# Half of the attention probabilities of six images turned by DMA through DRAM as 16-bit planes, and the group statistics turned on VectorE

## The chip, the cores and the metric

The kernel runs on all 8 cores of one Trainium2 chip. Each core works on 4 of the 32 images by itself; nothing passes between the cores. The metric is the device time of the slowest core in microseconds (us), the median of several runs. A core has five engines with a queue each: TensorE (PE), VectorE (DVE), ScalarE (ACT), GpSimd (POOL) and SyncE (SP), which here only issues transfers.

## What is computed

Two attention blocks, one behind the other, on images of 128 channels and 32 x 32 positions. The blocks differ in the number of groups (32, then 8).

```
x_norm = group_norm(x, gamma, beta)                 # groups of 4 or of 16 channels
x_r = x_norm.reshape(b, c, h * w).transpose(0, 2, 1)
q = x_r @ Wq.T + bq; k = x_r @ Wk.T + bk; v = x_r @ Wv.T + bv
sim = einsum('bnc,bmc->bnm', q, k) * c ** (-0.5)    # 1024 x 1024 for each image
attn = softmax(sim, axis=-1)
out = einsum('bnm,bmc->bnc', attn, v)
out = (out @ Wo.T + bo).transpose(0, 2, 1).reshape(b, c, h, w)
return x + out
```

## The kernel before

**Precision.** Matrix products run on numbers that are split into a high and a low part (`hn_split`, `g`, `v`, `probs_t`, each a pair HIGH, LOW), and every product is three: high with high, high with low, low with high. ScalarE makes the high part, VectorE then subtracts it from the original (which lies in PSUM) for the low part.

**Steps and slots.** A core has 8 "works": 4 images through block one, then the same 4 through block two. Work `a` has its scores in step `a`; there is one more step, the tail. A step has 8 slots, one for each tile of 128 queries. In a slot TensorE makes `scores` (tile against all 1024 keys, into one of two PSUM buffers), eight transposes of 128 x 128 of divided probabilities (a "turn": 4 query tiles times 256 keys, L785, into the one buffer `ps_trans`), `products` of the turn before it (values times turned probabilities, into `ps_out`), and a part of the projection of the next work ("q0", "q1" with three products each, "v0", "v1", "v2" with one small product for each tile). A work has 8 turns: quarters 0 to 3 are of query tiles 0 to 3, quarters 4 to 7 of tiles 4 to 7.

**Around TensorE.** VectorE takes the row maxima of a score tile (L1027), ScalarE its exponentials with their sum (L562), VectorE the reciprocal of the sum (L1035), and ScalarE (L569) or GpSimd (L432) divides. For a turn ScalarE copies the high part (L549, two halves of 512) and VectorE subtracts for the low part (L1043, two halves). For a projection ScalarE makes the high part (L540 for "q", L534 for "v") and VectorE the low part (L1017, L999). VectorE adds the finished output to the image (L1057) and takes the statistics (L923, L930); two single-column products on TensorE (`average`, L685) average them over the channels of a group; GpSimd makes the reciprocal root and normalises (L440, L458).

**Order.** Everything is written out by hand: each engine executes its instructions in the order of the code, and semaphores are waited for with constants. In a slot VectorE's order is reciprocal of the tile before, output, low part of the projection, maxima, low part of the turn; ScalarE's is high part of the projection, division, high part of the turn, exponentials. The names that the change touches are `AT_END` (which projection part stands at which slot's end), `ACT_DIVIDES` (which tiles ScalarE divides in which slot), `transposes`, `products`, `high_probs`, `low_probs`, the statistics, and SP's list of transfers.

Of the kernel before, what the change touches and what calls it, by code (L numbers as in the profile page):

```python
# [19 lines left out]
F32R = mybir.dt.float32r  # L20
ACT = mybir.ActivationFunctionType
# [12 lines left out]
BN = 6  # L34
HIGH, LOW = 0, 1
# [4 lines left out]
ACT_DIVIDES = {0: 7, 1: 0, 4: 2, 6: 4, 7: 6}  # L40


def by_act(a):

    return (7,) if a == 0 else tuple(ACT_DIVIDES.values())


def by_pool(a):

    return tuple(tile for tile in range(TILES) if tile not in by_act(a))  # L50


# [11 lines left out]
              "v0"), (1, "q0"), (1, "v1"), (1, "v2"), (2, "mean"), (1, "q1"))  # L64
BEHIND_SCORES = {}
# [4 lines left out]
BEHIND_TRANSPOSES = {}  # L70
# [18 lines left out]
for _f in range(2, STEPS):  # L89
    if _f > 2:  # L90
        AT_END[_f - 1, 1] = (_f, "mean")
    BEHIND_TRANSPOSES[_f - 1, 2 + late(_f - 1)] = (_f, "var")
    AT_END[_f - 1, 5] = (_f, "q0")
    AT_END[_f - 1, 6] = (_f, "v0")
    AT_END[_f - 1, 7] = (_f, "q1")
    AT_END[_f, 0] = (_f, "v1")
    BEHIND_SCORES[_f, 1] = (_f, "v2")


def front_order():  # L100

    order = [(0, "mean"), (0, "var")] + list(IN_OPENING)
    for a in range(1, STEPS):
        for slot in range(TILES):
            order += [at[a, slot] for at in (BEHIND_SCORES, BEHIND_TRANSPOSES, AT_END) if (a, slot) in at]
    return order
# [7 lines left out]
Work = namedtuple("Work", "block source to ready stored")  # L114


def two_blocks(nc, x, weights, vectors, out):
    ctx = ExitStack()
    with ctx:
# [26 lines left out]
        between = [sb(f"between{i}", [P, N]) for i in range(IMAGES)]  # L146
        result = sb("result", [P, N])
# [8 lines left out]
        probs_t = [split(f"probs_t{i}", [P, N]) for i in (0, 1)]  # L156
        neg_max = [sb(f"neg_max{i}", [P, TILES]) for i in (0, 1)]
# [4 lines left out]
        mean_var = sb("mean_var", [P, 2])  # L162
        neg_mean = sb("neg_mean", [P, 1])
# [42 lines left out]

        pv_done = sem("pv_done")
# [4 lines left out]
        rstd_ready = sem("rstd_ready")  # L212
        norm_ready = sem("norm_ready")
# [11 lines left out]
        STATS, NORM = 6, 2  # L225
        SETUP_PE, SETUP_ACT, SETUP_DVE = 2, 2, 5

        def wait(eng, semaphore, value):

            if value > 0:  # L230
                eng.wait_ge(semaphore, value)

# [67 lines left out]
        def turn(a, slot):  # L300

            return TILES * a + slot - 6

        def transposed(slot):

            return (0, slot + 2, True) if slot < 2 else (1, slot - 2, True) if slot < 6 else (0, slot - 6, False)

        def first(m):

            second_half = first_image_second_half_loaded if m == 0 else image_loaded[m]  # L310
            return Work(0, image[m], between[m], [(image_loaded[m], 16), (second_half, 16)], None)

        def second(m):

            return Work(1, between[m], result, [(out_done, 2 * m + 1), (out_done, 2 * m + 2)], 16 * m)

        def pipeline(opening, step):


            works = [None, *map(first, range(IMAGES)), *map(second, range(IMAGES)), None, None]  # L320
            opening(*works[1:4])
            for a in range(1, STEPS + 1):
                step(a, a % 2, *works[a:a + 3])

        def has_transposes(slot, before, now):

            return (before is not None or slot >= 6) and (now is not None or slot < 6)

        def has_products(slot, before, now):

            return (before is not None or slot >= 7) and (now is not None or slot < 7)

        def trans_banks(slot, now):

            return [ps_trans, *ps_scores][slot % 3] if now is None else ps_trans

        def made_before(a, slot):

            item = AT_END.get((a, slot - 1) if slot else (a - 1, TILES - 1))
            return item if item and item[1] != "mean" else None  # L340
# [12 lines left out]
        def act_divides(slot, a, parity, before, now):  # L353

            tile = ACT_DIVIDES.get(slot)
# [845 lines left out]
```

## Time and profile before

| | |
|---|---|
| median of 3 timed runs | 282.95 us (282.91 to 283.07) |
| the profiled execution | 285.02 us, span of its slowest core 283.2 us |
| spans of the cores | 280.0 to 283.2 us |
| mean granted TensorE clock, dies 0 and 1 | 0.999 and 0.989 |
| TensorE busy | 277.1 us, 98% of the span |
| VectorE, ScalarE, GpSimd busy | 221.2, 210.1 and 71.6 us |

The span runs from the first to the last instruction of the core; the profiled execution's own time has 1.8 us around it. Busy times are unions, so an instruction whose end overlaps the next one's start is not counted twice; a mean per instruction does hold that overlap, and the distance between two starts tells better what an instruction costs in a full queue. Idle time of an engine costs nothing while another one sets the pace.

### The profile page before, as it was taken

To read this page: it belongs to the slowest core of one execution; us is meant where nothing else is said; L and a number is where in the kernel's file an instruction comes from. 1 tells how busy PE (TensorE), PEld (TensorE's weight loads), DVE (VectorE), ACT (ScalarE), POOL (GpSimd) and SP (SyncE) were. 2 spreads that over 40 slices of the span, in tenths; PEclk is the share of its full clock that TensorE was granted. 3 is DMA by queue.
4 is the path that set the end of the run, shared out by engine and by line. 5 is a ranking of instruction groups with operands and counts; after the bars stand their busy time and mean duration, and the time that the engine had idled before them with its cause. 6 is when DMAs were issued, how large, how long until landed. Compare 5 with 4: busy or idle time off the path is not lost.

```text
span 283.2 us, 4390 instructions; the slowest of 8 cores (280.0 to 283.2 us)
## 1 busy us (share of the span) xinstructions
PE 277.1 (98%) x1553; PEld 236.1 (83%) x1553; DVE 221.2 (78%) x487; ACT 210.1 (74%) x352; POOL 71.6 (25%) x82
## 2 busy tenths in 40 slices
PE   7999999999999999999999999999999999999994
PEld 7978888888888888888888888888888888888882
DVE  2799877688897779878797888977798786977662
ACT  1458766888769886788769887698867887679741
POOL 3539500640045100640036100451006400111000
PEclk9998889999999999999999999999999999999999
DMA  6700000000000000000000000001000010000100
GB/s 172 199 1 2 0 2 1 0 2 0 1 3 0 0 0 2 0 1 2 1 0 2 0 0 2 0 0 46 33 0 2 0 74 0 2 0 2 75 37 37
DMA packets 2181, 5.00 MB, mean 18 GB/s; under 512 B 368, under 2 KB 880, under 8 KB 2160
## 3 DMA queue, kind: packets, MB, share of 16 engines
q1 hardware_dynamic: 2160, 4.73, 5.3%
q8 instruction: 12, 0.20, 0.3%
q14 instruction: 9, 0.07, 0.1%
HBM read 2.63 MB, written 2.10 MB: 17 GB/s over the span
## 4 chain that ended last, share of the span: by engine, by line
PE 95%; DVE 2%; POOL 0%; issue 0%; POOLq 0%; DVEq 0%
PE ps_trans L785 19%; PE ps_out L671 11%; PE ps_out L673 11%; PE ps_out L672 10%; PE ps_scores L755 10%; PE ps_scores L756 10%; PE ps_scores L758 10%; PE ps_front L716 5%; PE ps_scores L644 2%; PE ps_scores L785 1%; PE ps_front L672 1%; PE ps_front L673 1%; PE ps_front L671 1%; PE ps_front L685 1%; PE ps_out L716 1%
## 5 line engine op out<-in xcount | busy, mean ns | idle before, releaser
L549 ACT ACTIVATE probs_t_high<-ps_trans 128x512 fp32r<-128x512 f32 x120 | 65.2, 596 | 32.0 <-PE ps_trans L785 29.5
L1027 DVE CUSTOM_DVE_ANT_0 ps_scores<-ps_scores,row_term 128x1024 f32<-128x1024 f32 x62 | 76.1, 1228 | 10.5 <-PE ps_scores L758 9.5
L1043 DVE TENSOR_TENSOR probs_t_low<-ps_trans,probs_t_high 128x512 fp32r<-128x512 f32 x120 | 77.1, 683 | 8.2 <-ACT probs_t_high L549 7.3
L562 ACT ACTIVATE probs<-ps_scores,neg_max 128x1024 f32<-128x1024 f32 x62 | 69.5, 1120 | 3.3 <-DVE neg_max L1027 3.3
L785 PE MATMUL ps_trans<-identity,probs 128*128 128x128 f32 x480 | 62.7, 274 | 0.0
L785 PEld LDWEIGHTS ps_trans<-identity,probs 128*128 128x128 f32 x480 | 56.2, 141 | 7.3 <-issue 0.2
L671 PE MATMUL ps_out<-probs_t_high,v_high 128*128 128x512 f32 x128 | 55.9, 437 | 0.0
L673 PE MATMUL ps_out<-probs_t_high,v_low 128*128 128x512 f32 x128 | 50.5, 394 | 0.0
L672 PE MATMUL ps_out<-probs_t_low,v_high 128*128 128x512 f32 x128 | 50.4, 393 | 0.0
L755 PE MATMUL ps_scores<-hn_s_high,g_high 128*128 128x512 f32 x122 | 50.3, 412 | 0.0
L756 PE MATMUL ps_scores<-hn_s_low,g_high 128*128 128x512 f32 x122 | 48.3, 396 | 0.0
L432 POOL TENSOR_SCALAR probs<-probs,inv_sum 128x1024 f32<-128x1024 f32 x28 | 31.4, 1125 | 49.5 <-DVE inv_sum L1035 49.5
L569 ACT ACTIVATE probs<-probs,inv_sum 128x1024 f32<-128x1024 f32 x36 | 41.3, 1147 | 0.5 <-DVE inv_sum L1035 0.5
L758 PE MATMUL ps_scores<-hn_s_high,g_low 128*128 128x512 f32 x122 | 38.2, 395 | 0.0
L426 POOL TENSOR_TENSOR rstd<-var_eps,minus_half 128x1 f32<-128x1 f32 x8 | 4.5, 556 | 117.5 <-DVE var_eps L953 117.5
L673 PEld LDWEIGHTS ps_out<-probs_t_high,v_low 128*128 128x128 f32 x128 | 24.1, 188 | 5.7
L758 PEld LDWEIGHTS ps_scores<-hn_s_high,g_low 128*128 128x128 f32 x122 | 23.3, 191 | 5.2
L671 PEld LDWEIGHTS ps_out<-probs_t_high,v_high 128*128 128x128 f32 x128 | 24.3, 190 | 3.7 <-DVE probs_t_low L1043 0.5
L672 PEld LDWEIGHTS ps_out<-probs_t_low,v_high 128*128 128x128 f32 x128 | 24.4, 191 | 2.9
L756 PEld LDWEIGHTS ps_scores<-hn_s_low,g_high 128*128 128x128 f32 x122 | 23.3, 191 | 4.2
L755 PEld LDWEIGHTS ps_scores<-hn_s_high,g_high 128*128 128x128 f32 x122 | 23.3, 191 | 4.1
L458 POOL TENSOR_TENSOR hn_s_low<-hn,hn_s_high 128x512 fp32r<-128x512 f32 x15 | 19.6, 1305 | 14.9 <-ACT hn_s_high L518 14.7
(133 smaller groups left out, 283.2 us busy)
## 6 DMA issues: line engine op xcount, KB each, us to landing
image<-in_x SPq DMA_DIRECT2D x3, 512.0 KB, 8.3
out<-result SPq DMA_DIRECT2D x3, 512.0 KB, 2.9
image<-in_x SPq DMA_DIRECT2D x2, 256.0 KB, 3.2
w_raw<-in_weights SPq DMA_DIRECT2D x4, 128.0 KB, 4.6
out<-result SPq DMA_DIRECT2D x2, 256.0 KB, 2.4
column<-in_vectors SPq DMA_DIRECT2D x1, 6.0 KB, 3.5
```

What stands on the lines that cost most here:

```text
L549: act.activation(probs_t[slot % 2][HIGH][:, part], trans_banks(slot, now)[:, part], ACT.Copy) \
L562: act.activation(probs[parity][:, tile, :], scores_banks(a, tile)[:, :], ACT.Exp, scale=-1.0, bias=neg_max[parity][:, tile:tile + 1], accu ...
L569: act.activation(probs[parity][:, tile, :], probs[parity][:, tile, :], ACT.Copy, scale=inv_sum[parity][:, tile:tile + 1]).then_inc(act_div ...
L671: pe.matmul(ps, stationary[HIGH], moving[HIGH], start=start, stop=False)
L672: pe.matmul(ps, stationary[HIGH], moving[LOW], start=False, stop=False)
L673: return pe.matmul(ps, stationary[LOW], moving[HIGH], start=False, stop=stop)
L755: pe.matmul(ps, queries[HIGH], hn_split[parity][HIGH][:, keys], start=True, stop=False)
L756: pe.matmul(ps, queries[HIGH], hn_split[parity][LOW][:, keys], start=False, stop=False)
L758: mm = pe.matmul(ps, queries[LOW], hn_split[parity][HIGH][:, keys], start=False, stop=True)
L785: mm = pe.transpose(trans_banks(slot, now)[:, at:at + P], probs[parity][:, 4 * half + j, key:key + P], identity[:, :])
L1027: dve.tensor_tensor_reduce(out=banks[:, :], in0=banks[:, :], in1=row_term[parity][:, tile:tile + 1].broadcast_to([P, N]), scale=-1.0, scal ...
L1043: dve.tensor_tensor(low_part[:, part], trans_banks(slot, now)[:, part], high_part[:, part].bitcast(F32), ALU.subtract).then_inc(trans_empt ...
```

## The change

From work 2 on (`MOVED_FROM`) the turns 0 to 3 of each work leave TensorE. GpSimd, which now divides six of the eight tiles, copies each divided tile of 0 to 3 into two planes of 16 bits (`halves`: the low 16 bits of all numbers, then the high 16 bits). SP writes the planes to DRAM (512 KB) and fetches them with a transposing DMA into `moved`, where low and high halves of each number lie beside each other again. ScalarE's high part (`high_moved`) and VectorE's low part (`low_moved`) of such a turn are one instruction of 1024 columns each, from SBUF. Turns 4 to 7 stay as they were. Every turn and every product stands one slot later than before, and all products of a work stand in the next step. The group statistics of works 2 to 7 are turned by VectorE in blocks of 32 x 32, summed along the group, and finished by GpSimd's small instructions; the single-column products go. The sums are written over the image itself, so `between` and `result` go, and stores read the image.

```diff
+MOVED_FROM = 2
+MOVED = TILES // 2
+ACT_DIVIDES = {0: {}, 1: {4: 2, 6: 4, 7: 6, 8: 7}}
+STEADY_ACT_DIVIDES = {5: 4, 6: 5}
...
-    AT_END[_f - 1, 5] = (_f, "q0")
-    AT_END[_f - 1, 6] = (_f, "v0")
-    AT_END[_f - 1, 7] = (_f, "q1")
-    AT_END[_f, 0] = (_f, "v1")
-    BEHIND_SCORES[_f, 1] = (_f, "v2")
+    AT_END[_f - 1, 6] = (_f, "q0")
+    AT_END[_f - 1, 7] = (_f, "v0")
+    AT_END[_f, 0] = (_f, "q1")
+    AT_END[_f, 1] = (_f, "v1")
+    AT_END[_f, 2] = (_f, "v2")
...
+            def write_halves(b, tile):
+                n = moved_tile(b, tile)
+                sp.wait_ge(halves_ready, n + 1)
+                sp.dma_start(planes[n], halves[n % 2][:, :, :]).then_inc(halves_written[n % 2], 16)
+            def fetch_transposed(b, tile):
+                n = moved_tile(b, tile)
+                sp.wait_ge(halves_written[n % 2], 16 * (n // 2 + 1))
+                if tile == 0 and b > MOVED_FROM:
+                    sp.wait_ge(trans_emptied, 2 * turn(b - 1, 3) + 2)
+                sp.dma_start_transpose(moved[:, :, tile * P:(tile + 1) * P].bitcast(U16),
+                                       planes[n].rearrange("p h k -> (p h) k")).then_inc(moved_ready, 16)
+            for b in range(MOVED_FROM, STEPS):
+                if b >= IMAGES + 2:
+                    store(b - IMAGES - 2)
+                write_halves(b, 0)
+                for tile in range(1, MOVED):
+                    write_halves(b, tile)
+                    fetch_transposed(b, tile - 1)
+                fetch_transposed(b, MOVED - 1)
...
+            def halve(b, tile):
+                n = moved_tile(b, tile)
+                pool.wait_ge(pool_divided, divided(tile + 1, b)[1])
+                wait(pool, halves_written[n % 2], 16 * (n // 2))
+                pool.tensor_copy(halves[n % 2][:, :, :], probs[b % 2][:, tile, :].bitcast(U16)
+                                 .rearrange("p (k h) -> p h k", h=2)).then_inc(halves_ready, 1)
...
+            def high_moved(b, quarter):
+                wait(act, pv_done, turn(b, quarter) - 1)
+                act.wait_ge(moved_ready, 16 * moved_tile(b, MOVED))
+                act.activation(probs_t[quarter % 2][HIGH][:, :],
+                               moved[:, 2 * quarter:2 * quarter + 2, :].rearrange("p t q -> p (t q)"), ACT.Copy) \
+                    .then_inc(trans_high, 2)
...
+                    ahead = turn_in(a, slot) if now else (a - 1, slot + 3)
+                    if ahead and ahead[1] < TILES and (now or ahead[1] >= 4) and not is_moved(*ahead):
+                        transposes(*ahead)
+                    if product_in(a, slot):
+                        products(*product_in(a, slot))
...
+            def low_moved(b, quarter):
+                high_part, low_part = probs_t[quarter % 2]
+                dve.wait_ge(trans_high, 2 * turn(b, quarter) + 2)
+                dve.tensor_tensor(low_part[:, :], moved[:, 2 * quarter:2 * quarter + 2, :].rearrange("p t q -> p (t q)"),
+                                  high_part[:, :].bitcast(F32), ALU.subtract).then_inc(trans_emptied, 2)
```

How the order moves is seen best in the queues. First TensorE, the end of slot 7 of a middle step before (transposes, products, projection part "q1"), from the last two score products on:

```order
L758 MATMUL ps_scores<-hn_s_high,g_low 128x512 x2
L785 MATMUL ps_trans<-identity,probs 128x128 x8
L671 MATMUL ps_out<-probs_t_high,v_high 128x512
L672 MATMUL ps_out<-probs_t_low,v_high 128x512
L673 MATMUL ps_out<-probs_t_high,v_low 128x512
L671 MATMUL ps_out<-probs_t_high,v_high 128x512
L672 MATMUL ps_out<-probs_t_low,v_high 128x512
L673 MATMUL ps_out<-probs_t_high,v_low 128x512
L671 MATMUL ps_front<-hn_s_high,g_t_high 128x512
L672 MATMUL ps_front<-hn_s_low,g_t_high 128x512
L673 MATMUL ps_front<-hn_s_high,g_t_low 128x512
```

And the same piece in slot 0 of a middle step of the changed kernel, where "q1" stands now:

```order
L926 MATMUL ps_scores<-hn_s_high,g_low 128x512 x2
L839 MATMUL ps_out<-probs_t_high,v_high 128x512
L840 MATMUL ps_out<-probs_t_low,v_high 128x512
L841 MATMUL ps_out<-probs_t_high,v_low 128x512
L839 MATMUL ps_out<-probs_t_high,v_high 128x512
L840 MATMUL ps_out<-probs_t_low,v_high 128x512
L841 MATMUL ps_out<-probs_t_high,v_low 128x512
L839 MATMUL ps_front<-hn_s_high,g_t_high 128x512
L840 MATMUL ps_front<-hn_s_low,g_t_high 128x512
L841 MATMUL ps_front<-hn_s_high,g_t_low 128x512
```

The eight transposes are gone from slots 7, 0, 1 and 2, and products follow scores directly. Next VectorE, slot 7 of a middle step before (reciprocal, output, low "v0", maxima with their accumulator read, low part of the turn):

```order
L1035 RECIPROCAL inv_sum<-row_sum 128x1 [waits exp_done]
L1057 SCALAR_TENSOR_TENSOR between<-ps_out,b_out,image 128x512 [waits pv_done]
L990 TENSOR_SCALAR row_term<-ps_front,r_bias 128x3 [waits front_high]
L999 TENSOR_TENSOR v_low<-ps_front,v_high 128x384 [waits front_high]
L1027 ISA ps_scores,neg_max<-ps_scores,row_term 128x1024 [waits row_term_ready,scores_ready]
L1027 ISA neg_max 128x1
L1043 TENSOR_TENSOR probs_t_low<-ps_trans,probs_t_high 128x512 [waits trans_high] x2
```

And slot 7 of the changed kernel, up to the reciprocal with which slot 0 begins:

```order
L1215 RECIPROCAL inv_sum<-row_sum 128x1 [waits exp_done]
L1197 SCALAR_TENSOR_TENSOR g_low<-ps_front,g_bias,g_high 128x512 [waits front_high]
L1207 ISA ps_scores,neg_max<-ps_scores,row_term 128x1024 [waits row_term_ready,scores_ready]
L1207 ISA neg_max 128x1
L1245 SCALAR_TENSOR_TENSOR image<-ps_out,b_out,image 128x512 [waits pv_done]
L1230 TENSOR_TENSOR probs_t_low<-moved,probs_t_high 128x1024 [waits trans_high]
L1097 BN_AGGR gather<-bn 128x2 [waits stats_chain]
L1099 STREAM_TRANSPOSE gathered<-gather 128x64 [waits stats_chain]
L1102 TENSOR_REDUCE group_sum<-gathered 128x2 [waits statistics_gathered]
L1215 RECIPROCAL inv_sum<-row_sum 128x1 [waits exp_done]
```

The output has moved behind the maxima, the low part of the turn is one instruction on SBUF data, and three statistics instructions follow it. Last GpSimd, all of a middle step before:

```order
L426 TENSOR_TENSOR rstd<-var_eps,minus_half 128x1 [waits stats_chain]
L432 TENSOR_SCALAR probs<-probs,inv_sum 128x1024 [waits inv_sum_ready]
L440 TENSOR_SCALAR hn<-between,gain,shift 128x512 [waits norm_ready] x2
L458 TENSOR_TENSOR hn_s_low<-hn,hn_s_high 128x512 [waits hn_high_ready,hn_ready]
L432 TENSOR_SCALAR probs<-probs,inv_sum 128x1024 [waits inv_sum_ready]
L458 TENSOR_TENSOR hn_s_low<-hn,hn_s_high 128x512 [waits hn_high_ready,hn_ready]
L432 TENSOR_SCALAR probs<-probs,inv_sum 128x1024 [waits inv_sum_ready]
```

And a middle step of the changed kernel behind four small statistics instructions (the first two divisions are of tile 7 of the step before and of tile 0):

```order
L551 TENSOR_SCALAR gather_back<-group_spread_sum 128x32 [waits group_spread_sums_ready]
L563 TENSOR_SCALAR probs<-probs,inv_sum 128x1024 [waits inv_sum_ready] x2
L573 COPY halves<-probs 128x2048 [waits halves_written0,pool_divided]
L557 TENSOR_TENSOR rstd<-scattered,minus_half 128x1 [waits terms_scattered]
L563 TENSOR_SCALAR probs<-probs,inv_sum 128x1024 [waits inv_sum_ready]
L573 COPY halves<-probs 128x2048 [waits halves_written1,pool_divided]
L563 TENSOR_SCALAR probs<-probs,inv_sum 128x1024 [waits inv_sum_ready]
L573 COPY halves<-probs 128x2048 [waits halves_written0,pool_divided]
L563 TENSOR_SCALAR probs<-probs,inv_sum 128x1024 [waits inv_sum_ready]
L573 COPY halves<-probs 128x2048 [waits halves_written1,pool_divided]
L580 TENSOR_SCALAR hn<-image,gain,shift 128x512 [waits norm_ready] x2
L598 TENSOR_TENSOR hn_s_low<-hn,hn_s_high 128x512 [waits hn_high_ready,hn_ready] x2
```

GpSimd has four more divisions and four copies in a step, and the normalisation stands behind them.

## Rows read from the trace of the kernel before

**Rows 1.** The page's busy times of the engines.
```profile
PE 277.1 (98%) x1553; PEld 236.1 (83%) x1553; DVE 221.2 (78%) x487; ACT 210.1 (74%) x352; POOL 71.6 (25%) x82
```
**Rows 2.** The page's chain that ended last: by engine, by line.
```profile
PE 95%; DVE 2%; POOL 0%; issue 0%; POOLq 0%; DVEq 0%
PE ps_trans L785 19%; PE ps_out L671 11%; PE ps_out L673 11%; PE ps_out L672 10%; PE ps_scores L755 10%; PE ps_scores L756 10%; PE ps_scores L758 10%; PE ps_front L716 5%; PE ps_scores L644 2%; PE ps_scores L785 1%; PE ps_front L672 1%; PE ps_front L673 1%; PE ps_front L671 1%; PE ps_front L685 1%; PE ps_out L716 1%
```
**Rows 3.** Windows of 33 us: stretch, length, busy us of each engine.
```profile
94.50:127.50 33.00, 32.97 (x188) 27.97 (x187) 27.19 (x60) 26.59 (x45) 7.96 (x8) 1.00 0.00 1
...
160.50:193.50 33.00, 32.97 (x188) 27.95 (x187) 27.27 (x60) 26.61 (x45) 7.96 (x8) 1.00 0.00 0
```
**Rows 4.** The chain in order of time, one slot: start us, us, what.
```profile
134.38 0.23 PE ps_scores L755
...
135.75 0.87 PE ps_trans L785 x8
136.62 0.24 PE ps_out L671
...
138.01 0.67 PE ps_front L716 x6
138.68 0.23 PE ps_scores L755
```
**Rows 5.** Timeline of two stretches: start us, us, engine, line, operation.
```profile
134.42 0.69 ACT L540 ACTIVATE g_high<-ps_front,g_bias 128x512 fp32r<-128x512 f32 x1 [0.29 <-PE ps_front L673]
...
135.15 0.75 DVE L1017 SCALAR_TENSOR_TENSOR g_low<-ps_front,g_bias,g_high 128x512 fp32r<-128x512 f32 x1 [0.82 <-ACT g_high L540]
...
135.81 1.22 DVE L1027 CUSTOM_DVE_ANT_0 ps_scores<-ps_scores,row_term 128x1024 f32<-128x1024 f32 x1
...
138.72 0.49 ACT L534 ACTIVATE v_high<-ps_front 128x384 fp32r<-128x384 f32 x1 [0.26 <-PE ps_front L716]
...
139.25 0.22 DVE L990 TENSOR_SCALAR row_term<-ps_front,r_bias 128x3 f32<-128x3 f32 x1 [0.59 <-ACT v_high L534]
...
139.85 1.27 DVE L923 BATCH_NORM_STATS2 bn<-between 128x6 f32<-128x512 f32 x2
...
141.81 1.22 DVE L1027 CUSTOM_DVE_ANT_0 ps_scores<-ps_scores,row_term 128x1024 f32<-128x1024 f32 x1
...
142.87 0.28 PE L685 MATMUL ps_front<-mean_var,averager 128*128 128x1 f32 x2
...
142.95 1.28 DVE L1043 TENSOR_TENSOR probs_t_low<-ps_trans,probs_t_high 128x512 fp32r<-128x512 f32 x2
143.00 0.48 PE L755 MATMUL ps_scores<-hn_s_high,g_high 128*128 128x512 f32 x1
...
144.14 0.19 ACT L562 ACTIVATION_READ_ACCUMULATOR probs<-ps_scores,neg_max 128x1 f32 x1
...
144.47 0.16 DVE L1035 RECIPROCAL inv_sum<-row_sum 128x1 f32<-128x1 f32 x1
```
**Rows 6.** Timeline of the opening, GpSimd and VectorE at the same time.
```profile
10.42 1.01 POOL L446 TENSOR_SCALAR hn_s_high<-image,gain,shift 128x512 fp32r<-128x512 f32 x1
...
11.01 0.82 DVE L977 TENSOR_TENSOR hn_s_low<-hn,hn_s_high 128x384 fp32r<-128x384 f32 x1
```
**Rows 7.** VectorE's groups by form: busy us, mean ns of one.
```profile
L999 DVE TENSOR_TENSOR v_low<-ps_front,v_high 128x384 fp32r<-128x384 f32 x13 | 7.1, 547 | 0.0
```
**Rows 8.** GpSimd's groups by form.
```profile
L432 POOL TENSOR_SCALAR probs<-probs,inv_sum 128x1024 f32<-128x1024 f32 x28 | 31.3, 1122 | 49.6 <-DVE inv_sum L1035 49.6
L458 POOL TENSOR_TENSOR hn_s_low<-hn,hn_s_high 128x512 fp32r<-128x512 f32 x15 | 19.6, 1305 | 14.9 <-ACT hn_s_high L518 14.7
...
L440 POOL TENSOR_SCALAR hn<-image,gain,shift 128x512 f32<-128x512 f32 x7 | 5.4, 774 | 2.7 <-DVE shift L964 2.7
```
**Rows 9.** The page's transfers: operation, count, KB each, us to landing.
```profile
image<-in_x SPq DMA_DIRECT2D x3, 512.0 KB, 8.3
out<-result SPq DMA_DIRECT2D x3, 512.0 KB, 2.9
```

More of the change, by code:

```diff
@@ L20 @@
 F32R = mybir.dt.float32r
+U16 = mybir.dt.uint16
 ACT = mybir.ActivationFunctionType
@@ L104, in front_order @@
         for slot in range(TILES):
-            order += [at[a, slot] for at in (BEHIND_SCORES, BEHIND_TRANSPOSES, AT_END) if (a, slot) in at]
+            order += [AT_END[a, slot]] if (a, slot) in AT_END else []
     return order
@@ L156, in two_blocks @@
         probs_t = [split(f"probs_t{i}", [P, N]) for i in (0, 1)]
+        planes = nc.dram_tensor("planes", [MOVED * (STEPS - MOVED_FROM), P, 2, N], U16, kind="Internal").ap()
+        halves = [sb(f"halves{i}", [P, 2, N], U16) for i in (0, 1)]
+        moved = sb("moved", [P, TILES, HALF])
         neg_max = [sb(f"neg_max{i}", [P, TILES]) for i in (0, 1)]
@@ L351, in setup_score_ready, with act_divides @@
             return SETUP_PE * l + (1 if l == 0 else SETUP_PE)
-        def act_divides(slot, a, parity, before, now):
-            tile = ACT_DIVIDES.get(slot)
-            if a == 0 or tile is None or (before if tile >= slot else now) is None:
-                return None
-            return (8 * a + tile - 8, 1 - parity, tile) if tile >= slot else (8 * a + tile, parity, tile)
+        def act_divides(a, slot):
+            for b, at in ((a, slot), (a - 1, slot + TILES)):
+                if 0 < b < STEPS and at in act_divides_of(b):
+                    tile = act_divides_of(b)[at]
+                    return TILES * b + tile, b % 2, tile
+            return None
         def divided(tiles, a):
@@ L492, in step @@
                         low_hn(a + 1, 0)
+                        low_hn(a + 1, 1)
+                if a == 1:
+                    first_, second, third = by_pool(a)
+                    statistics()
+                    divide(8 * a + first_, parity, first_)
+                    reciprocal_of_scattered(a + 1)
+                    normalised(a + 1, after.source, 0)
+                    normalised(a + 1, after.source, 1)
                     divide(8 * a + second, parity, second)
-                    if after:
-                        low_hn(a + 1, 1)
+                    low_hn(a + 1, 0)
+                    low_hn(a + 1, 1)
                     divide(8 * a + third, parity, third)
+                    return
+                statistics()
+                if a > 2:
+                    divide(8 * a - 1, 1 - parity, 7)
+                if now:
+                    for tile in range(MOVED):
+                        divide(8 * a + tile, parity, tile)
+                        halve(a, tile)
+                        if after and tile == 0:
+                            reciprocal_of_scattered(a + 1)
+                    normalise()
+                    divide(8 * a + 6, parity, 6)
             pipeline(opening, step)
@@ L1141, in step @@
                         reciprocals(8 * a + slot - 1, of, last)
-                    if before and slot in (3, 7):
-                        output(slot // 4, a - 1, before)
+                    if a == 1 and slot in (3, 7):
+                        output(slot // 4, 0)
+                    if a > 1 and slot == 4:
+                        output(0, a - 1)
                     if made_before(a, slot):
```

382 lines of the change are left out of this document (224 added, 158 removed).

## The prediction

> **What bounds the kernel now.** I read the page's first row first: TensorE is busy for 277.1 of 283.2 us, VectorE 78%, ScalarE 74%, GpSimd 25% [rows 1]. The chain that ended last agrees: 95% of it is TensorE, and 19% of it is the transposes of L785 [rows 2]. The windows then show a period: one step (one image's attention, eight slots) takes 33.0 us, three times over, with 32.97 us of TensorE in it, 27.2 to 27.3 of VectorE and 26.6 of ScalarE [rows 3]. So time taken from TensorE is time gained only until VectorE and ScalarE, or what they hand to each other, set the pace; at present they trail it by under 6 us a step. The chain in order of time gives TensorE's prices: scores of a tile 1.37 us (134.38 to 135.75), eight transposes 0.87, the products of a turn 1.39 (136.62 to 138.01), a "v" piece 0.67 [rows 4]. A "q" projection is three products of 0.23 each, like the scores' first, so 0.69.
>
> **What the change removes.** Six images times four turns: 24 groups of eight transposes at 0.87 are 20.9 us [rows 4]. The averages of six images, two each, go too: 12 at 0.14 (from 142.87, where one starts, to the next scores at 143.00) are 1.7 us [rows 5]. Together 22.6 us, all on the path; TensorE's own need falls from 33.0 to 33.0 - 4 x 0.87 - 2 x 0.14 = 29.2 us a step. ScalarE divides 18 tiles instead of 36 (1, 5 and six times 2), so it gets room and no ScalarE bound appears.
>
> **What it adds, and where.** A moved turn has no transposes, so slots 7, 0, 1 and 2 shrink from 3.63 to 2.76 us plus their projection, and three things get close there.
>
> (a) *The hand-over between ScalarE and VectorE.* A slot's high and low projection parts stand ahead of its maxima, and the high part stands behind the exponentials of the tile before. From rows: maxima start 141.81, exponentials end 144.33, so 2.52 us; then ScalarE's high "q" to VectorE's low part 0.73 (134.42 to 135.15) and 0.66 more to the maxima (135.81), together 3.91 us from maxima to maxima; for a "v" piece 0.53 + 0.60 (138.72, 139.25, 139.85), 3.65; for the short piece I take 3.37, 0.14 less on either side. TensorE alone would take 3.44 to 3.46 in these slots. Today's slot with its transposes is 4.3 (134.38 to 138.68) and covers it [rows 4].
>
> (b) *VectorE's own work in slot 7.* Behind the maxima stand the output (as long as the low "q" part, 0.66, and it waits for this slot's products), the low part of the moved turn, the statistics and, in slot 0, the "v" piece. The moved low part is one instruction of 1024 columns on SBUF data; no row has one, so I take the two halves of today, 1.20 us (142.95 to 144.15) [rows 5]. Three small statistics instructions, each waiting for the one ahead, I put at 0.6, from the 0.22 of a row of three columns [rows 5].
>
> (c) *The port.* At 10.42 GpSimd starts an instruction of 1.01 us; at 11.01 VectorE starts a subtraction of two SBUF operands, 384 columns, and takes 0.82 us, where the same form with one operand in PSUM takes 0.547 [rows 6, 7]. A wait until 11.43, where GpSimd ends, and 0.4 for the columns fits. The moved low part is such an instruction, and its partners are now GpSimd's division (1.12) and the copy into planes [rows 8]. The copy has no row either. 2048 elements at the division's 1.1 ns are 2.25 us, which I take, since both read one tensor; at the subtraction's 2.55 ns (1305 for 512) they are 5.2 us; the lower end is the division's 1.12, if elements of 16 bits go twice as fast. The Trainium skill (SBUF — State Buffer, Who interferes with whom) says that a VectorE instruction with two SBUF inputs and a GpSimd instruction that reads SBUF lock each other out for the whole instruction; by that rule the wait is up to the whole copy, and the trace's row agrees as far as one row can.
>
> Walked through, in us from the end of slot 6's scores. Maxima of tile 7 start at 4.5 (TensorE sets that), the output at 5.9, the moved part ends 7.7, statistics 8.3, maxima of tile 0 at 9.0 (hand-over alone: 8.2). Moved part of slot 0 ends 11.4, maxima of tile 1 at 12.9. GpSimd: division 7 until 12.5 (behind the statistics and the port), division 0 until 13.6, copy 0 until 15.85. The moved part of slot 1 wants 14.25, gets 15.85, ends 17.0; maxima of tile 2 at 17.7. Copy 1 ends 20.5, so the moved part of slot 2 runs until 21.65; maxima of tile 3 at 22.5. TensorE reaches slot 4's products at 25.4, and its work up to there is 22.6: a stall of 2.8 us a step. Without the port the same walk gives 0.85.
>
> (d) *The way through DRAM.* Turn 0 needs all four tiles. Its loop: ScalarE's high part at 3.8, reciprocal of tile 3 at 22.5 + 2.66 = 25.2 (141.81 to 144.47 for the 2.66 [rows 5]), division and copy with their waits 3.6, then the write W and the transposing read F, then the high part again: 25.0 + W + F. That is hidden while W + F is at most 7.0. For W the stores say 2.9 (512 KB) [rows 9]; the read of the tile before runs beside it, so 3.0 to 4. For F no transposing transfer is in the trace. Below: the lone store, 2.9. Above: the image loads, 512 KB in 8.3 us with others queued [rows 9]. A lone read is nearer to the lone store, and transposing writes small pieces: I take 4.0, and W + F = 7.0, just hidden. The Trainium skill (Advanced Engine Details and Errata, X-Bar Transpose) has transposing transfers as fast as plain ones; DMA: Bandwidth & Descriptors (Latency and other measured facts) has 261 GB/s for a non-contiguous one, 2.0 us for 512 KB beside the fixed part. By the first F would be 2.9, by the second about 4; no row here shows one.
>
> GpSimd: seven divisions, four copies, and the normalisation (2 x 0.77 + 2 x 1.3) are 7.9 + 9.0 + 4.1 = 21 us of 32, today 8.0 [rows 3, 8]; the next image's low part is done at about 32.7 against TensorE's need at 34.3, so 1.6 us are left there.
>
> The stores from the image buffer, the removed buffers and the shift of every turn by one slot cost nothing: the stores start as soon as their sum is made, and TensorE's total is unchanged. In the tail turn 0 of the last image has neither scores nor a projection in front: products could start at 5.7 and their operand is there at 7.85, 2.1 us, and 0.5 for what follows.
>
> **The sum.** Steps 3 to 7 stall 5 x 2.8 = 14.0, the tail 2.6: 16.6 against 22.6 saved, so -6.0 us. The profiled execution took 285.0 (span 283.2, 1.8 around it), the median of the timed runs 282.95, 0.7% below it; the difference applies to both: 279.0 there, **277.0 us** as median. I call a difference within 0.2% (0.6 us) none, as that is about what a measurement of this kernel tells apart.
>
> **The rivals.**
> 1. *Transposing reads are slow.* The four reads of each image lie in one queue, and the last one is on the loop (d). From W + F = 7.0 on each us costs six times: at 8.0 (F = 5.0) the gain is gone, at F = 8.3 it is 277 + 6 x 4.3 = 303 us. For it: the loads' 8.3 and that write and read share the engines; against it: the lone store's 2.9. ScalarE would sit in front of the high part in slot 7.
> 2. *The port costs nothing and the reads are short.* The stall is 0.85: 282.95 - 22.6 + 5 x 0.85 + 2.6 = 267 us. For it: only one row shows the port, and the copy may be shorter than 2.25.
> 3. *GpSimd becomes the bound.* At 5.2 us a copy, copy 3 ends at 12.5 + 4 x 6.35 = 37.9 instead of 28.6 (25.2 and 3.4), and every step waits 9.3 us longer: 277 + 6 x 9.3 = 333 us. It decides from about 3.3 us a copy, where a tile takes longer than its slot.
> 4. *Nothing comes of it*: W + F within 0.1 us of 8.0, or hand-overs of 1 us a step that I missed.
>
> **How the numbers follow.** Forecast (271 to 281.5) 0.40, rival 2 (264 to 271) 0.18, rival 1 0.30, rival 3 0.06, rival 4 0.06. Faster 0.40 + 0.18 = 0.58, same 0.06, slower 0.36. The range runs from rival 2's 266 up into rival 1, to F = 7.5 (277 + 6 x 3.5 = 298); beyond lie a part of rival 1 (0.09), rival 3 and a little below 266. The forecast's own range is 271 to 281.5.
>
> **What would show it.** The window of a step: 32 us (33 today), TensorE busy about 29. L950 with 320 transposes instead of 512. TensorE idle before the products of slots 1 to 3, released by VectorE's moved low part; that part at 1.2 us when GpSimd is idle and 2 to 3 in slots 1 and 2. The copies at 2.25 us, transposing reads landing in 4. The prediction is wrong if ScalarE's high part in slot 7 waits for a DMA (rival 1), if the copies are over 3.3 us (rival 3), or if the moved parts never exceed 1.2 (rival 2).

## The result and the profile after

The changed kernel takes 290.5 us (median of 5 runs, 288.4 to 296.8) against 282.9 us (282.5 to 283.1) on the same chip: the ratio is 1.024, with a 95% interval of 1.021 to 1.027. It is slower by 2.4%, where 277.0 us and faster were forecast; 290.5 lies inside the range of 266 to 298. (Executions in which one die has a lower granted clock take longer and are left out of the ratios; the profiled one is of that kind, 0.979 on die 0 against 0.991, so what follows was read on core 3 of die 0 and again on core 5 of die 1.)

The page's busy times and its chain, by engine and by line, to be held against [rows 1, 2]:

```profile
PE 259.8 (90%) x1337; PEld 213.5 (74%) x1337; DVE 232.3 (81%) x463; ACT 189.2 (66%) x310; POOL 151.3 (53%) x155
...
PE 26%; DMA 23%; DVE 19%; POOL 9%; issue 9%; ACT 7%; SPq 6%; POOLq 0%; DVEq 0%; ACTq 0%
```

TensorE lost 17.3 us of busy time and 216 matmuls (192 transposes and 24 others), as the change says. But the chain, 95% TensorE before, is now 26% TensorE and 23% DMA: a transfer is on the path, and no engine is the bound. The groups of the moved part and the transfers:

```profile
L1230 DVE TENSOR_TENSOR probs_t_low<-moved,probs_t_high 128x1024 fp32r<-128x1024 f32 x24 | 43.4, 1808 | 16.7 <-ACT probs_t_high L718 16.7
...
L573 POOL COPY halves<-probs 128x2048 uint16<-128x2048 uint16 x24 | 45.3, 1889 | 1.5
L718 ACT ACTIVATE probs_t_high<-moved 128x1024 fp32r<-128x1024 f32 x24 | 25.3, 1055 | 26.9 <-DMA moved<-planes 23.2
...
planes<-halves SPq DMA_DIRECT2D x24, 512.0 KB, 3.3
...
moved<-planes SPq DMA_TRANSPOSE x24, 5.5
```

The copy is 1.89 us (2.25 forecast), the write lands in 3.3 us (3.0), the transposing read in 5.5 us (4.0). The waits of core 3 (who for whom: us in total, times, longest) hold the sentence by which the prediction was to fall, ScalarE's high part waiting for a DMA, once in each of the six images; the last line is the same wait on core 5:

```profile
ACT probs_t_high L718 <- DMA moved<-planes: 23.2, 6, 6.4
PE ps_out L839 <- DVE probs_t_low L1230: 22.0, 14, 4.9
...
DVE probs_t_low L1230 <- ACT probs_t_high L718: 16.7, 9, 4.8
...
ACT probs_t_high L718 <- DMA moved<-planes: 18.0, 6, 4.0
```

In what follows W is the time of a step's last write and F that of its last read, each from the start of its issue to its landing. One round of loop (d), in the chain of core 3 in order of time (start us, us, what), from the moved part of slot 2 over division and copy of tile 2 to the next step's moved part:

```profile
145.83 2.70 DVE probs_t_low L1230
...
149.13 1.14 POOL probs L563
...
150.32 1.90 POOL halves L573
...
152.24 0.34 SPq L472
...
152.62 2.90 SPq L482
...
155.56 4.63 DMA planes<-halves
160.20 0.02 issue
160.22 4.95 DMA moved<-planes
...
165.27 1.07 ACT probs_t_high L718
```

SP's queue first issues tile 2's write (L472, 0.34 us), then is held for 2.90 us by the issue of tile 1's transposing read (L482), and then issues the last write. GpSimd's rows say what that hold costs here: tile 3's copy starts at 153.40 and takes 1.89, so it ends at 155.29, and the write is late by 0.27 us. In the last image of the same core it is late by 1.70 us, as the copy ends at 254.49 and the issue of a read has the queue until 256.15:

```profile
252.60 1.89 POOL L573 COPY halves<-probs 128x2048 uint16<-128x2048 uint16 x1
...
251.83 4.32 SPq L482 DMA_TRANSPOSE moved<-planes  x1
256.19 0.56 SPq L472 DMA_DIRECT2D planes<-halves  x1
```

In the step shown first the write then takes 4.63 us, beside the reads of tiles 1 and 2, and its own read 4.95, so W + F = 9.6 us. Over the six images it is 9.2 to 13.4 on core 3 and 9.9 to 11.0 on core 5, and 10.5 as the mean of all cores (W 5.0, F 5.5), with the write another 0.55 us late as a mean. ScalarE, its work before done, waits for it:

```profile
162.44 0.70 ACT L702 ACTIVATE g_high<-ps_front,g_bias 128x512 fp32r<-128x512 f32 x1
165.27 1.06 ACT L718 ACTIVATE probs_t_high<-moved 128x1024 fp32r<-128x1024 f32 x1 [2.14 <-DMA moved<-planes]
```

The port is there too. VectorE's moved low part in slots 0, 1 and 2 of the same step, and GpSimd's rows of that time:

```profile
137.32 1.22 DVE L1230 TENSOR_TENSOR probs_t_low<-moved,probs_t_high 128x1024 fp32r<-128x1024 f32 x1
...
141.19 2.78 DVE L1230 TENSOR_TENSOR probs_t_low<-moved,probs_t_high 128x1024 fp32r<-128x1024 f32 x1
...
145.69 2.84 DVE L1230 TENSOR_TENSOR probs_t_low<-moved,probs_t_high 128x1024 fp32r<-128x1024 f32 x1
```

```profile
141.00 1.89 POOL L573 COPY halves<-probs 128x2048 uint16<-128x2048 uint16 x1
...
145.56 1.89 POOL L573 COPY halves<-probs 128x2048 uint16<-128x2048 uint16 x1
```

It takes 1.22 us alone, and 2.78 and 2.84 us where a copy was started up to 0.2 us ahead of it: it ends 1.1 us (1.08 and 1.08) behind the copy's end at 142.89 and 147.45, nearly as if it had done nothing until then. The rule of the Trainium skill that was quoted (SBUF — State Buffer, Who interferes with whom) is what these rows show.

Windows of two steps of core 5, for [rows 3], from one step's first exponential to the next one's (stretch, length, busy us of PE, PEld, DVE, ACT, POOL, granted clock, DMA share, GB/s):

```profile
97.80:131.20 33.40, 30.14 (x151) 23.98 (x150) 29.93 (x57) 23.04 (x38) 21.85 (x20) 1.00 0.53 126
131.20:164.70 33.50, 30.08 (x151) 23.98 (x150) 29.93 (x56) 23.01 (x38) 21.84 (x20) 1.00 0.57 126
```

At the full granted clock TensorE works 30.1 us and stands idle for 3.3 to 3.4. The 16 DMA engines, idle before, are half busy.

### The profile page after: what moved, and what is told of

Same layout as the page of the kernel before. It is cut to its first block, busy times and chain, and to the rows that moved or that the text cites. A ratio compares the mean times of both kernels' runs of the same rounds, so it can differ in the third digit from the quotient of the medians.

```text
span 288.0 us, 4044 instructions; the slowest of 8 cores (281.4 to 288.0 us)
## 1 busy us (share of the span) xinstructions
PE 259.8 (90%) x1337; PEld 213.5 (74%) x1337; DVE 232.3 (81%) x463; ACT 189.2 (66%) x310; POOL 151.3 (53%) x155
## 4 chain that ended last, share of the span: by engine, by line
PE 26%; DMA 23%; DVE 19%; POOL 9%; issue 9%; ACT 7%; SPq 6%; POOLq 0%; DVEq 0%; ACTq 0%
DMA planes<-halves 11%; DMA moved<-planes 11%; DVE probs_t_low L1230 7%; SPq L482 5%; POOL halves L573 5%; DVE ps_scores L1207 5%; PE ps_out L839 4%; ACT probs_t_high L718 3%; POOL probs L563 3%; PE ps_trans L950 3%; PE ps_out L841 3%; PE ps_out L840 3%; PE ps_scores L923 3%; PE ps_scores L924 2%; PE ps_scores L926 2%
## 5 line engine op out<-in xcount | busy, mean ns | idle before, releaser
L563 POOL TENSOR_SCALAR probs<-probs,inv_sum 128x1024 f32<-128x1024 f32 x46 | 51.5, 1123 | 56.2 <-DVE inv_sum L1215 55.6
L1230 DVE TENSOR_TENSOR probs_t_low<-moved,probs_t_high 128x1024 fp32r<-128x1024 f32 x24 | 43.4, 1808 | 16.7 <-ACT probs_t_high L718 16.7
L1223 DVE TENSOR_TENSOR probs_t_low<-ps_trans,probs_t_high 128x512 fp32r<-128x512 f32 x76 | 48.8, 683 | 4.4 <-ACT probs_t_high L711 4.2
L841 PE MATMUL ps_out<-probs_t_high,v_low 128*128 128x512 f32 x128 | 51.5, 403 | 0.0
L840 PE MATMUL ps_out<-probs_t_low,v_high 128*128 128x512 f32 x128 | 51.3, 401 | 0.0
L711 ACT ACTIVATE probs_t_high<-ps_trans 128x512 fp32r<-128x512 f32 x76 | 41.1, 592 | 15.2 <-PE ps_trans L950 13.6
L573 POOL COPY halves<-probs 128x2048 uint16<-128x2048 uint16 x24 | 45.3, 1889 | 1.5
L718 ACT ACTIVATE probs_t_high<-moved 128x1024 fp32r<-128x1024 f32 x24 | 25.3, 1055 | 26.9 <-DMA moved<-planes 23.2
L950 PE MATMUL ps_trans<-identity,probs 128*128 128x128 f32 x304 | 39.6, 273 | 0.0
L950 PEld LDWEIGHTS ps_trans<-identity,probs 128*128 128x128 f32 x304 | 35.5, 141 | 5.4 <-issue 0.2
```

Source lines behind the costliest of these rows:

```text
L563: pool.tensor_scalar(probs[parity][:, tile, :], probs[parity][:, tile, :], inv_sum[parity][:, tile:tile + 1], 1.0, ALU.mult, ALU.mult) \
L573: pool.tensor_copy(halves[n % 2][:, :, :], probs[b % 2][:, tile, :].bitcast(U16) .rearrange("p (k h) -> p h k", h=2)).then_inc(halves_read ...
L840: pe.matmul(ps, stationary[HIGH], moving[LOW], start=False, stop=False)
L841: return pe.matmul(ps, stationary[LOW], moving[HIGH], start=False, stop=stop)
L950: mm = pe.transpose(trans_banks(b, quarter)[:, at:at + P], probs[b % 2][:, 4 * half + j, key:key + P], identity[:, :])
L1230: dve.tensor_tensor(low_part[:, :], moved[:, 2 * quarter:2 * quarter + 2, :].rearrange("p t q -> p (t q)"), high_part[:, :].bitcast(F32), ...
```

## The experiments

Every kernel ran beside runs of the kernel before on its chip, where that took 285.4 to 285.5 us as median, between 282.2 and 287 us but for one run of 321.6. Sometimes a core or two get through the opening 3 to 5 us later. There the loads land as they do elsewhere, but TensorE is slower: in the profile of the kernel with neither transfers nor copies, core 4 does 26 matmuls between 9 and 14 us and core 0 does 37. Why stays open. So ratios have intervals of about 1%, and the steps in the trace tell more. A step is taken from one step's first exponential to the next one's: 33.0 us before. The changed kernel itself was not run again beside them, so its 290.5 us comes from runs in which the kernel before took 282.9.

**The two causes apart.** Leaving out one or both of them shows what each is worth. Without the transfers (the moved buffer is set once, so the turned values are left out; the copies stay):

```diff
-                write_halves(b, 0)
-                for tile in range(1, MOVED):
-                    write_halves(b, tile)
-                    fetch_transposed(b, tile - 1)
-                fetch_transposed(b, MOVED - 1)
...
+                pool.memset(moved[:, :, :], 0.001).then_inc(moved_ready, 1)
```

> Leaves out the write and the transposing read of the planes (the moved turns read a buffer set once); copies, divisions and everything else stay. Theory A (the way through DRAM is the loop that sets the pace: its 3.3 us write and 5.5 us read are 1.8 us a step more than the 7.0 that could hide, and when write and read run together more): without them only hand-over and port are left, a stall of 2.4 us a step with the copy's measured 1.89 us, so 282.9 - 22.6 + 5 x 2.4 + 2.6 = 275 us, ratio to the kernel before 0.97. Theory B (the port and the hand-over between ScalarE and VectorE take all that TensorE saves, the transfers are hidden behind them): 288 to 291 us, as the changed kernel.

Measured: 278.4 us (275.7 to 278.9), ratio 0.977 (0.968 to 0.986), steps of 31.2, then 32.15. The moved low part still takes 1851 ns. So the transfers cost 290.5 - 278.4 = 12 us, and this is within 1.5 us of the forecast for the changed kernel with transfers just hidden.

Without the copies (transfers stay; the planes written are constants):

```diff
-                pool.tensor_copy(halves[n % 2][:, :, :], probs[b % 2][:, tile, :].bitcast(U16)
-                                 .rearrange("p (k h) -> p h k", h=2)).then_inc(halves_ready, 1)
+                pool.sem_inc(halves_ready, 1)
```

> Leaves out GpSimd's copies into planes; the transfers run as before, on a buffer set once. Theory A: the loop loses 1.9 us of copy and about 3 us of port waits, so 33.4 - 4.9 = 28.5 us a step, under TensorE's and the hand-over's 30.1; about 268 to 272 us. Theory B: the port is gone too, 267 to 270 us. If the copies were off the path, 288 to 291 us.

Measured: 278.4 us as median of four runs (275.4, 276.5, 280.3, 284.1), a miss. The port's cost is gone, as this group shows:

```profile
L1233 DVE TENSOR_TENSOR probs_t_low<-moved,probs_t_high 128x1024 fp32r<-128x1024 f32 x24 | 29.6, 1233 | 14.7 <-ACT probs_t_high L721 14.7
...
planes<-halves SPq DMA_DIRECT2D x24, 512.0 KB, 4.5
...
moved<-planes SPq DMA_TRANSPOSE x24, 6.4
```

But without copies between them the transfers follow each other more closely, and each takes longer: 4.5 and 6.4 us instead of 3.3 and 5.5. The issue of the reads also holds SP's queue for longer: it is 13% of the page's chain, 5% in the changed kernel, and the last write of a step starts 1.7 us behind its tile's division as a mean (up to 3.7). What the loop won at GpSimd it lost in the transfers and in their queue. That was the first sign that these durations are not a property of one transfer.

Without both:

> Leaves out both the transfers and the copies. What is left is TensorE's 29.2 us a step and the hand-over: 267 us by both theories (stall 0.85 a step and 2.6 in the tail). If it stays above 275, there is a cause that neither theory has (the shift of the turns by a slot, the statistics, TensorE's clock).

Measured: 266.6 us (264.5 to 268.3), ratio 0.937 (0.927 to 0.947), steps of 29.6, moved low part 1213 ns, chain 96% TensorE. That is rival 2's 267 us, and TensorE's forecast need of 29.2 with 0.4 on top.

**What the read costs: its kind, its queue, or its neighbours.** First a plain read in place of the transposing one (the turn itself is left out, and the copy keeps each number whole; it takes 1890 ns as before):

```diff
-                sp.dma_start_transpose(moved[:, :, tile * P:(tile + 1) * P].bitcast(U16),
-                                       planes[n].rearrange("p h k -> (p h) k")).then_inc(moved_ready, 16)
+                sp.dma_start(moved[:, :, tile * P:(tile + 1) * P].bitcast(U16),
+                             planes[n].rearrange("p h (t k) -> p (h t) k", k=2 * P)).then_inc(moved_ready, 16)
```

> The read from DRAM doesn't transpose: a plain transfer of the same 512 KB into the same buffer (and the copy keeps the numbers whole, so that they stay numbers), so what TensorE multiplies isn't the transposed tile. Theory A1 (it is the transposing read that costs more than the lone store's 2.9 us assumed below): the read lands in 3 to 3.5 us instead of 5.5, and issues in 0.4 us of SP's queue instead of 2.8; write and read together about 6.5, all hidden, so 276 to 279 us, as with no transfers at all (278.4). Theory A2 (any read and write that run together cost this): the read stays at 5 us or more and the time at 286 to 291.

Measured: 283.9 us (283.0 to 288.4), ratio 0.9995 (0.995 to 1.004), between the two theories:

```profile
planes<-halves SPq DMA_DIRECT2D x24, 512.0 KB, 3.6
...
moved<-planes SPq DMA_DIRECT2D x24, 512.0 KB, 5.6
```

A plain read in this place lands in 5.6 us, the transposing one in 5.5. Turning is not what makes it land late. What differs is the issue: 0.5 us of SP's queue instead of 2.8 (1.4 to 5.9). In every step of every core the last write now starts 0.03 us behind its copy, where it was 0.55 late as a mean, and W and F come down a little, from 5.0 and 5.5 to 4.8 and 5.1. That is 1.2 us less a step, and the likely source of the 6.6 us between the two kernels, though no run took the issue time away alone. So about half of the 12 us that the transfers cost goes when the reads don't transpose.

Then the writes moved out of SP's queue, into ScalarE's, so that no write stands behind a read's issue:

```diff
+                    if now and a >= MOVED_FROM and 0 <= slot - 2 < MOVED:
+                        write_halves(a, slot - 2)
```

> The writes of the planes are issued from ScalarE's queue, two slots behind their tile, instead of SP's; nothing else changes. If a good part of the loop is that the last write stands behind the issue of a transposing read in SP's queue (up to 2.9 us in a step), this is 4 to 10 us faster than the changed kernel: 280 to 286. If it is the transfers themselves on the shared engines, it stays at 288 to 291 us.

Measured: 298.7 us (297.4 to 304.7), ratio 1.047 (1.037 to 1.056): worse than both theories. Writes take 4.5 us, reads 6.6. The copies now wait for the buffer (2.9 us, none before), so the writes start later at their place in ScalarE's order (the last one 1.1 us behind its copy as a mean), and more of them lie beside reads. How the 8 us divide between these was not told apart.

The last question was whether the last write and read of a step are long by themselves or by their neighbours. Of each image's four reads only the last is made:

```diff
-                if tile == 0 and b > MOVED_FROM:
+                if b == MOVED_FROM:
+                    sp.wait_ge(moved_ready, 1)
+                if b > MOVED_FROM:
...
-                    fetch_transposed(b, tile - 1)
```

> All writes and GpSimd copies stay; of the four transposing reads of an image only the last is made (the buffers that the other three would fill are set once and left alone, so that part of the computation is left out). The last write and the last read of a step then run with no other read beside them. Two theories of why the last write and read take 9.6 to 10.2 us in the changed kernel. By the first they are long because of the neighbouring tile's read, which shares the DMA engines with the write and holds SP's queue for 2.8 us ahead of it: then the write takes 3.0 to 3.3 us, the lone read about 4, the sum of about 7 is hidden and the kernel takes 276 to 280 us, like the kernel without transfers (278.4). By the second a transposing read of 512 KB takes 5.5 us by itself: then write and read take 8.5 to 8.8 us, 1.5 to 1.8 above what is hidden, in six steps: 277 + 6 x 1.6 = about 287, 285 to 288 us.

Measured: 278.0 us (276.8 to 280.8, and one run of 290.9), ratio 0.981 (0.973 to 0.988), as the first theory has it.

```profile
planes<-halves SPq DMA_DIRECT2D x24, 512.0 KB, 2.6
...
moved<-planes SPq DMA_TRANSPOSE x6, 4.3
```

Those rows are of the slowest core: W + F = 6.9 us, which are the 3.0 and 4.0 of the forecast. Core by core the median of all writes is 2.6 to 2.8, but that of the six reads is 4.3 to 4.7 on four cores and 5.5 to 5.9 on the other four, where a core's own other reads are gone; what makes them longer there (the other cores' transfers, say) was not tried. As means of all cores W is 3.0 (5.0 in the changed kernel) and F 5.1 (5.5): it is the write that the other reads made long. As they were left out on all cores at once, what a core's own reads do is not told apart from what those of the others do. Core 3 had the longest read, and its chain and ScalarE's rows show from when on such a loop is felt:

```profile
177.78 1.90 POOL halves L574
...
179.70 2.79 DMA planes<-halves
182.48 0.02 issue
182.50 7.55 DMA moved<-planes
...
190.16 1.07 ACT probs_t_high L720
```

```profile
129.64 1.12 ACT L737 ACTIVATE probs<-ps_scores,neg_max 128x1024 f32<-128x1024 f32 x1 [1.71 <-DVE neg_max L1209]
...
156.29 1.06 ACT L720 ACTIVATE probs_t_high<-moved 128x1024 fp32r<-128x1024 f32 x1 [0.92 <-DMA moved<-planes]
...
161.79 1.12 ACT L737 ACTIVATE probs<-ps_scores,neg_max 128x1024 f32<-128x1024 f32 x1 [1.87 <-DVE neg_max L1209]
...
190.16 1.06 ACT L720 ACTIVATE probs_t_high<-moved 128x1024 fp32r<-128x1024 f32 x1 [2.64 <-DMA moved<-planes]
...
195.05 1.12 ACT L737 ACTIVATE probs<-ps_scores,neg_max 128x1024 f32<-128x1024 f32 x1 [1.41 <-DVE neg_max L1209]
```

W + F is 10.3 there and ScalarE waits 2.64, so it begins to wait from about 7.7 us on (7.0 forecast; the copy is 0.36 us shorter than it was put at). But a wait is not yet a longer step. With a wait of 0.92 us the step from 129.64 to 161.79 is 32.15 us long, as with no transfers, and so is the step before it with a wait of 1.22; with 2.64 the next is 33.26, 1.1 us longer. Over all cores of this run, of the kernel with plain reads and of the changed kernel, no step is longer by more than 0.05 us where the way from the copy's end to the landed read is at most 9.0 us, and from some 9.3 us on the excess is paid for nearly in full.

**How much to move.** With nothing moved, but the statistics, the divisions and the shift by one slot kept (`MOVED_FROM = 8`):

> Nothing goes through DRAM and there are no copies; every turn is on TensorE again. What stays of the change are the statistics on VectorE and GpSimd, the divisions moved to GpSimd, the stores from the image and the shift by one slot. TensorE saves 1.7 us of averages and nothing else: 281.2 us, ratio 0.994. If the new statistics or the shift cost something of their own: 283 or more.

Measured: 283.2 us (280.0 to 284.4), ratio 0.991 (0.986 to 0.996). Its steps are 32.3 us, so 0.7 less than before, where 0.28 was forecast for the averages. The chain is 97% TensorE. Where the other 0.4 us a step come from stays open.

With a part of the turns moved, the last ones of the four, which have the most time until they are needed; only their keys are copied, written and read:

```diff
+FIRST_MOVED = 2
+KEYS = (TILES // 2 - FIRST_MOVED) * 256
-    return b >= MOVED_FROM and quarter < TILES // 2
+    return b >= MOVED_FROM and FIRST_MOVED <= quarter < TILES // 2
```

> Moves only turns 2 and 3 of each work through DRAM (keys 512 to 1023), turns 0 and 1 go back to TensorE. Half the bytes, copies of half the length, and the data are wanted in slot 1 instead of slot 7, about 7 us later. TensorE's need is 31.0 us a step. Theory A: the loop gets 7 us and more of room, nothing waits for a transfer, 282.9 - 1.7 - 12 x 0.87 = 270.8 plus a stall of 0.5 to 1.2 a step: 273 to 277 us, faster than both. Theory B: VectorE's moved parts of slots 1 and 2 are still blocked by a copy, at most 0.95 us each, 276 to 280 us. If the number of transfers counts and not their size or place: 286 to 290.

Measured: 273.7 us (270.8 to 273.8), ratio 0.960 (0.951 to 0.969). Three turns (`FIRST_MOVED = 1`):

> Turns 1, 2 and 3 go through DRAM, turn 0 stays on TensorE: 18 groups of transposes gone, 384 KB instead of 512 per transfer, wanted in slot 0, 3.5 us later than in the changed kernel. TensorE's need is 30.1 us a step. Theory A: write and read are 3.5 + 4.2 = 7.7 us against 25 - 0.5 + 7.7 = 32.2 less 3.5 of room = 28.7, hidden; the port costs about 1.5 to 2 us a step, so 31.9 a step or a little less: 275 to 279 us, no better than with two turns (273.7). If the port's waits fit into the room that TensorE's extra turn gives: 269 to 272 us.

Measured: 278.7 us (276.5 to 280.2), ratio 0.977 (0.969 to 0.986). Its steps are 32.2 us, 2.1 above the 30.1 that TensorE was put at. It is not the transfers that set this pace: ScalarE waits for a read once, for 0.5 us, in six images of core 3, the slowest, and never on the other cores. But the moved low part is back at 1818 ns, and the step is as long as with four turns and no transfers (32.15). This points to the port as what the third turn is lost to, as expected, though no run moved three turns without copies. One turn (`FIRST_MOVED = 3`):

> Only the last turn's 256 keys of each tile are moved by DMA (128 KB), and turns 0 to 2 stay on TensorE. If each group of transposes that leaves TensorE is worth 0.87 us and the rest is hidden, as in the kernel with turns 2 and 3 moved (273.7), the time is 283.2 - 6 x 0.87 = about 278, 277 to 279 us: slower than with two turns moved, faster than with none. If what is won with two turns came from elsewhere (the shorter GpSimd copy alone, say), one turn would be at or below 273.7.

Measured: 282.0 us as median of four runs (278.8, 280.1, 283.9, 306.5), ratio 0.984 (0.975 to 0.994); the steps are 31.4. The median misses the expected 277 to 279, the step fits: 32.3 - 0.87 = 31.4. And two turns once more:

> The kernel with turns 2 and 3 alone moved, once more with more rounds for a narrower interval: 0.96 of the time of the kernel before, 271 to 274 us.

Measured: 272.0 us (270.4 to 274.6, and one run of 307.3), ratio 0.959 (0.951 to 0.968). Its busy times and chain, a window of a step, and its copies and transfers:

```profile
PE 261.8 (98%) x1433; PEld 221.0 (82%) x1433; DVE 220.5 (82%) x475; ACT 191.1 (71%) x322; POOL 127.2 (47%) x155
...
PE 98%; DVE 1%; POOL 0%; issue 0%; POOLq 0%
```

```profile
129.90:160.60 30.70, 30.70 (x168) 25.82 (x167) 27.25 (x58) 23.39 (x39) 17.53 (x20) 1.00 0.30 70
```

```profile
L574 POOL COPY halves<-probs 128x1024 uint16<-128x1024 uint16 x24 | 24.9, 1036 | 1.5
...
planes<-halves SPq DMA_DIRECT2D x24, 256.0 KB, 2.5
...
moved<-planes SPq DMA_TRANSPOSE x24, 3.6
```

TensorE is busy for all of the step, and the chain is 98% TensorE: with two turns everything else is hidden again. The version beats the kernel before by 4% and the changed kernel by 6%.

| turns moved of each image | step, us | median, us |
|---|---|---|
| 0 | 32.3 | 283.2 |
| 1 | 31.4 | 282.0 |
| 2 | 30.7 | 273.7 and 272.0 |
| 3 | 32.2 | 278.7 |
| 4 (the change) | 32.5 to 35.6 | 290.5 |
| 4, transfers left out | 32.15 | 278.4 |
| 4, transfers and copies left out | 29.6 | 266.6 |

(The lengths are those of steps 3, 4 and 5, on all cores of the profiled execution.)

## Why the prediction was wrong, step by step

**What is removed** held. With transfers and copies left out the kernel takes 266.6 us, and each turn less is a step shorter by 0.7 to 0.9 us (0.87 forecast) as long as TensorE is the bound.

**(a) the hand-over and (c) the port** held in kind and place. The moved low parts of slots 1 and 2 take 2.78 and 2.84 us; the copy was put 0.36 us too long. With both at work and the transfers gone a step is 32.15 us, 2.95 above TensorE's need of 29.2 (2.8 forecast). With the copies gone too it is 29.6: 0.4 for the hand-over (0.85 forecast) and 2.55 for the port (1.95). TensorE's need itself came out lower: the step with nothing moved, 32.3, less four times 0.87 is 28.8, and by that count the hand-over is 0.8. Where two turns are moved, the low part still meets copies (mean 1350 ns), but TensorE covers it.

**(d) the way through DRAM** is the step that failed. It said "I take 4.0, and W + F = 7.0, just hidden". The prediction priced the last write and read as if each were alone, though it had said itself that the read of the tile before runs beside the write. On the loop W was 5.0 and F 5.5 as means of all cores, 10.5 together, and the last write started another 0.55 us late (up to 2.07), held in SP's queue by the issue of a transposing read, a wait that the prediction does not have at all. So the way was 11.1 us long instead of 7.0. The runs show three parts of this. With the other reads gone W falls to 3.0 and the time returns to 278.0, so the write was long by its neighbours. The read was put too low even alone: it takes 4.3 to 4.7 us on four cores and 5.5 to 5.9 on the other four. And with plain reads, which land after as long a time, the hold in the queue is gone and the time is 283.9, so about half of the cost goes with the transposing kind of read, most likely by its issue. Rival 1 had the right place and sign, and named the sharing of the engines; its title ("transposing reads are slow") is right of the issue and not of the landing.

The room was mis-sized too, and the other way. The prediction has every us above 7.0 cost six times. Measured, nothing is paid up to 9.0 to 9.3 us from the copy's end. With 9.1 for the room (9.3 gives 1.2 us less), an estimate made afterwards from the kernel without transfers is 278.4 + 6 x (11.1 - 9.1) = 290.4 us for the change, measured 290.5, and 278.4 + 6 x (9.9 - 9.1) = 283.2 for plain reads, measured 283.9. With the prediction's own room and sum the same way gives 277 + 6 x (11.1 - 7.0) = 301.6 us. That 290.5 lies inside the stated range is therefore partly luck: a way 4 us too short and a room 2 us too small stand against each other.

**The other rivals** did not come: the moved low parts reach 2.8 us (against rival 2), GpSimd is busy 53% and the copy far from 3.3 us (against rival 3). Of the chances, 0.30 for rival 1 was too little for a case in which the sum stood exactly at its limit, each us above it was put at six and the only evidence for the read was another operation's.

## What to carry to other kernels

A transfer on a loop is priced with what runs beside it and with what its queue does before it: here the same write took 3.0 us with no reads beside it and 5.0 among its neighbours' reads, and the issue of those reads held it back by up to 2 us. A wait that a profile shows is not yet lost time either: here the first 1.2 us of it cost nothing. If a sum comes out "just hidden" and the price is paid in every step, the chance of the cheap side is not above one half. And moving work off the bound engine is a matter of how much: two turns of four gave 4%, four turns lost 2.4%. The third turn already gave nothing, with hardly a transfer waited for and VectorE's low parts at 1.8 us again beside GpSimd's longer copies, and the fourth put the write and the read on the path. So look for the amount at which the old bound still covers the new path.

## What the runs showed of the hardware

- A transposing read of 512 KB holds the queue that issues it for 2.8 us (1.4 to 5.9; 1.9 to 2.1 as medians of a core where three of four reads are left out), a plain one of the same size for 0.5; both land 5.5 to 5.6 us after the start of their issue. The Trainium skill (Advanced Engine Details and Errata, X-Bar Transpose) has transposing transfers as fast as plain ones, and the time to landing agrees.
- GpSimd's copy of 16-bit numbers with a stride of two takes 1889, 1463 and 1037 ns for 2048, 1536 and 1024 elements of each partition: 0.83 ns for each and 0.19 us on top, less than the 1.1 ns of its division of 32-bit numbers [rows 8]. The stride costs nothing: the copy without it, beside the plain reads, takes 1890 ns.
- The medians of a core's writes and transposing reads are 3.3 to 3.7 and 5.5 to 6.2 us with 512 KB, 2.9 to 4.5 and 4.4 to 5.8 with 384 KB, 2.2 to 2.9 and 3.4 to 4.5 with 256 KB. Alone, a write of 512 KB takes 2.6 to 2.8 us and a transposing read 4.3 to 5.9, by core.
